# A four-layer attention and expert model on one core: the keys' projections moved into the layer norm's phase

## The chip, the cores and the metric

The kernel runs on one core of a Trainium2 chip. The metric is the device time of one execution in microseconds. Three runs of the kernel before took 2843.79, 2845.03 and 2846.02 us; their median is 2845.03 us. The profile is of one further execution.

## The reference, cut to what matters

Four layers, each `x + attention(layernorm(x))` and then `x + experts(layernorm(x))`, all in f32. x and the context are 4 batches of 512 tokens of 256 numbers. Layers 0 to 2 have attention with 16 heads of 16 numbers, whose keys and values come from the context, which is the same in all layers, and whose queries come from the normalised x:

```python
q = proj(layernorm(x), Wq, bq)          # (B, 16, 512, 16)
k = proj(ctx_1024, Wk, bk)
v = proj(ctx_1024, Wv, bv)
# layer 1 alone: q = apply_rope(q), k = apply_rope(k)
scores = einsum('bhqd,bhkd->bhqk', q, k) / sqrt(16)
# layer 2 alone: scores are masked
out = einsum('bhqk,bhkd->bhqd', softmax(scores), v) @ Wo.T + bo
```

Layer 3's attention has one head of 256 numbers and a path of its own, which the change doesn't touch. Nor does it touch the experts.

## The kernel before, in words

f32 products are made of three matmuls each: every operand is held as a high part (cast to fp32r) and a low part (the rest), and `product` (L79) multiplies high by high, high by low and low by high.

A heads attention (layers 0 to 2) is a series of phases with a barrier between them. In `layernorm_phase` (L204) SP loads the weights; ScalarE casts their high parts and VectorE subtracts for their low parts (L273 to L275); then for eight pairs of token tiles VectorE and GpSimd normalise (L221; every fourth tile is GpSimd's), PE transposes into PSUM, ScalarE casts the high part of xnT (L333) and VectorE takes the low part. In layer 2 a short `mask_phase` follows, which loads the fourth mask block, turns the mask into penalties on VectorE (L393) and transposes it.

`heads_attend_phase` (L441) then projects. An item is one projection of 128 rows by 512 tokens; each of the four batches has six, in the order k, k, q, q, v, v (`item`, L509). A key or query item takes 6 matmuls of 512 columns, with rope 12 (each weight also in a turned form). It then goes through ScalarE (bias, L830, then the high part, L838; with rope VectorE does three operations instead of the bias, L784 to L790), through GpSimd (the low part, L76) and to SP, which stores the high and the low part to HBM, 256 KB each (`store`, L558). There are two rooms for the full value and four for its parts; the parts lie in the tile `probs`, in which the exponentials later go, so ScalarE waits for all stores before its first exponential (L845). From HBM each group of four heads is loaded back with its rows spread over the partitions (`load_stacks`, L529: 4 DMAs for keys, 4 for queries), once all stores of that batch have landed.

PE does the first 12 items (`FIRST`), then LEAD = 36 score units (`maxima_scores`, L644; VectorE takes the row maxima of each, L772, through a ring of three PSUM banks) with one of the other 12 items behind every third of them. Then comes the main loop of 64 steps, which starts with the first exponential. Layer 1 has two PSUM rooms for items, the others four.

## Time and profile before

| | |
|---|---|
| median of three runs | 2845.03 us |
| profiled execution: its time, and the span of its instructions | 2856.05 us, 2854.2 us |
| PE busy | 2223.6 us, 78% of the span |
| VectorE busy | 1774.7 us, 62% |
| ScalarE busy | 1223.7 us, 43% |
| GpSimd busy | 833.4 us, 29% |
| the queue that SP fills | 242.11 MB, 28.1% of 16 DMA engines' span |

The profiled execution took 11.02 us more than the median of the runs. Start times count from the start of its span. Busy shares are means over stages that have different limits: the first items of the three attentions start at 38.09, 668.30 and 1728.93 us, and all that the change touches lies from some 20 us (layer 0), 21 us (layer 1) and 31 us (layer 2) ahead of these to the first exponential. The clock of PE is given as the share of full speed that was granted: 1.00 is 2.4 GHz and 0.50 is 1.2 GHz, and a mean between them is a mix of the two in time.

### The profile page before, as it was taken

The numbers are of one execution on the slowest core, as the hardware profiler recorded it, in microseconds if no ns is written. First come the engines' busy times: TensorE is split into PE (matmuls) and PEld (weight loads), VectorE is DVE, ScalarE is ACT, GpSimd is POOL, SyncE is SP. The second block draws the span as 40 slices with busy tenths as digits, with TensorE's granted clock in tenths as the row PEclk, the third lists the DMA queues.
The fourth block names the chain that finished last, engine by engine and source line by source line (L and its number), as shares of the span: only waits on it lengthen the run. The fifth ranks groups of instructions, "written<-read, shape, count | busy, mean of one in ns | idle before, by whom it ended". The sixth has DMA issues, their size and how long they took to land. (4 is left out here: it accounts for less than half of the span.)

```text
span 2854.2 us, 40332 instructions
## 1 busy us (share of the span) xinstructions
PE 2223.6 (78%) x13814; PEld 1644.7 (58%) x13818; DVE 1774.7 (62%) x3598; ACT 1223.7 (43%) x1733; POOL 833.4 (29%) x695
## 2 busy tenths in 40 slices
PE   5898639967998629999999988899635927709992
PEld 4433429965433428878787866233325926609992
DVE  4597438966796457767575774577244746716663
ACT  3476416632476424444444434566513503314440
POOL 4100333344100404334343433000244244141114
PEclk8799869988899769999999988899867968859996
DMA  4432037734331013222222324221014421044213
GB/s 141 138 100 67 16 113 231 229 102 126 106 79 38 8 55 94 84 84 84 84 89 78 89 94 142 78 59 46 6 44 164 144 68 48 25 140 144 96 52 98
DMA packets 169486, 262.72 MB, mean 92 GB/s; under 512 B 23184, under 2 KB 103465, under 8 KB 169232
## 3 DMA queue, kind: packets, MB, share of 16 engines
q1 hardware_dynamic: 161648, 242.11, 28.1%
q0 software_dynamic: 7680, 18.52, 2.3%
q8 instruction: 97, 1.59, 0.2%
q14 instruction: 61, 0.50, 0.1%
HBM read 206.20 MB, written 55.05 MB: 92 GB/s over the span
## 5 line engine op out<-in xcount | busy, mean ns | idle before, releaser
L811 ACT ACTIVATE att_probs<-att_ST 128x1024 f32<-128x1024 f32 x384 | 378.3, 1023 | 206.5 <-PE att_ST L672 103.9
L76 POOL TENSOR_TENSOR experts_W_low<-experts_raw,experts_W_high 128x768 fp32r<-128x768 f32 x136 | 251.2, 1848 | 436.6 <-ACT experts_W_high L2095 436.6
L772 DVE TENSOR_REDUCE att_M<-att_SA 128x1 f32<-128x512 f32 x512 | 318.6, 682 | 81.1 <-PE att_SA L657 79.0
L76 DVE TENSOR_TENSOR experts_hid_low<-experts_full,experts_hid_high 128x512 fp32r<-128x512 f32 x136 | 244.8, 1800 | 105.6 <-ACT experts_hid_high L2100 105.6
L657 PE MATMUL att_SA<-att_Ks,att_Qs 48*128 48x512 f32 x768 | 278.7, 514 | 20.3 <-DMA att_Qs<-qparts 8.8
L76 POOL TENSOR_TENSOR matrices_W_low<-matrices_raw,matrices_W_high 128x2048 fp32r<-128x2048 f32 x29 | 133.9, 4616 | 367.0 <-ACT matrices_W_high L1753 367.0
L81 PE MATMUL experts_Y<-matrices_W_high,experts_hT_high 128*128 128x256 f32 x768 | 226.5, 295 | 1.8 <-DVE experts_hT_low L76 1.8
L672 PE MATMUL att_ST<-att_Qs,att_Ks 50*128 50x512 f32 x768 | 188.8, 468 | 47.5 <-DMA att_Qs<-att_mT 22.2
L657 PEld LDWEIGHTS att_SA<-att_Ks,att_Qs 48*128 48x128 f32 x768 | 113.8, 194 | 185.3 <-DVE att_M L772 110.9
L709 PE MATMUL att_O<-att_probs,att_Vg 128*32 128x512 f32 x1536 | 214.5, 632 | 1.6 <-ACT att_probs L811 1.6
L83 PE MATMUL experts_Y<-matrices_W_high,experts_hT_low 128*128 128x256 f32 x768 | 214.7, 280 | 0.0
L82 PE MATMUL experts_Y<-matrices_W_low,experts_hT_high 128*128 128x256 f32 x768 | 214.5, 279 | 0.0
L768 DVE CUSTOM_DVE_ANT_0 heads_spread<-att_SA,heads_pen 128x512 bf16<-128x512 f32 x256 | 161.9, 687 | 75.5 <-PE att_SA L657 62.1
L1809 DVE CAST experts_hT_high<-experts_h 128x320 fp32r<-128x320 f32 (+1 forms) x320 | 175.3, 555 | 49.8 <-ACT experts_h L1763 48.9
L81 PE MATMUL experts_Hb<-experts_xgT_high,matrices_W_high 128*128 128x320 f32 (+1 forms) x640 | 193.1, 302 | 3.8 <-DVE experts_xgT_low L76 3.0
L82 PE MATMUL experts_Hb<-experts_xgT_low,matrices_W_high 128*128 128x320 f32 (+1 forms) x640 | 191.8, 300 | 0.0
L83 PE MATMUL experts_Hb<-experts_xgT_high,matrices_W_low 128*128 128x320 f32 (+1 forms) x640 | 191.7, 300 | 0.0
L2109 ACT ACTIVATE experts_sil<-experts_G 128x512 f32<-128x512 f32 x136 | 81.3, 598 | 243.5 <-PE experts_CB L2065 243.5
L81 PE MATMUL experts_Y<-experts_W_high,experts_hid_high 128*128 128x256 f32 x544 | 178.2, 328 | 0.0
L672 PEld LDWEIGHTS att_ST<-att_Qs,att_Ks 50*128 50x128 f32 x768 | 96.9, 196 | 127.9 <-issue 56.9
L1710 PE MATMUL experts_T<-kept_identf,experts_xg 128*128 128x128 f32 x192 | 38.6, 289 | 167.3 <-DMA experts_xg<-xg 165.9
L2095 ACT CAST experts_W_high<-experts_raw 128x768 fp32r<-128x768 f32 x136 | 113.8, 837 | 101.7 <-PE experts_Y L83 101.6
(376 smaller groups left out, 5934.0 us busy)
## 6 DMA issues: line engine op xcount, KB each, us to landing
experts_raw<-in_w_gated SPq DMA_DIRECT2D x136, 384.0 KB, 3.1
matrices_raw<-in_L_ffn_w SPq DMA_DIRECT2D x32, 1024.0 KB, 6.5
matrices_raw<-in_L_ffn_W SPq DMA_DIRECT2D x16, 1024.0 KB, 6.6
kparts<-att_probs SPq DMA_DIRECT2D x48, 256.0 KB
qparts<-att_probs SPq DMA_DIRECT2D x48, 256.0 KB
att_Ks<-kparts SPq DMA_DIRECT2D x96, 128.0 KB, 2.9
att_Qs<-qparts SPq DMA_DIRECT2D x96, 128.0 KB, 3.3
matrices_raw<-in_L_ffn_c_fc SPq DMA_DIRECT2D x8, 1024.0 KB, 6.3
```

Source lines behind the costliest of these rows:

```text
L76: return vector.tensor_tensor(pair.low, full, pair.high.bitcast(F32), ALU.subtract)
L81: nc.tensor.matmul(out, lhsT.high, rhs.high, start=start, stop=False, skip_group_check=True)
L82: nc.tensor.matmul(out, lhsT.high, rhs.low, start=False, stop=False, skip_group_check=True)
L83: return nc.tensor.matmul(out, lhsT.low, rhs.high, start=False, stop=stop, skip_group_check=True)
L657: nc.tensor.matmul(SA[:, slot, :], Qs[rows, g, j2, qt * P:(qt + 1) * P], Ks[rows, g, j2, :], start=True, stop=True).then_inc(sa_ready, 1)
L672: mm = nc.tensor.matmul(ST[:, j2, r, :], Ks[rows, g, j2, kt * P:(kt + 1) * P], Qs[rows, g, j2, :], start=True, stop=not masked)
L709: mm = nc.tensor.matmul(O[j * HS:(j + 1) * HS, :], Vg[:, g, kt, j, :], probs[:, kt % 2, j % J2, j // J2, :], start=(kt == 0), stop=(kt == ...
L768: ins = nc.vector.tensor_tensor_reduce(masked_scores[:, at % 2, :], SA[:, at % RING, :], k.pen[:, G // NG * TPB + qt, :], 1.0, 2 * NEG, AL ...
L772: ins = nc.vector.tensor_reduce(M[:, G % 2, c:c + 1], SA[:, at % RING, :], AX.X, ALU.max)
L811: nc.scalar.activation(probs[:, kt % 2, j2], ST[:, j2], ACT.Exp).then_inc(exp_done, 1)
L1809: nc.vector.tensor_copy(part(n).high, h[:, j % HR, :]).then_inc(h_high, 1)
L2095: nc.scalar.copy(W.high[:, e % NW], raw[:, e % NW]).then_inc(w_high, 1)
```

## The change

The keys of all four batches (8 items of a layer) are projected, split and stored in the norm's phase, by a new class `Keys` with two or four PSUM banks of its own. Their parts lie in the room of V, in four slots; their full values in the room of Wo, as before. PE's key item p stands ahead of the transposes of pair p. In layers 0 and 2 ScalarE does a key's bias and high part ahead of its cast for pair p; in layer 1 VectorE does the three rope operations of key p - 1 behind the low part of pair p - 2, and ScalarE its high part later. GpSimd does the low parts between and behind its normalisations. SP stores them within the phase. Wk (and Wk_turn) is split ahead of the second half's statistics.

In the attention's phase the items left are two queries of batch 0, then all eight values (`FIRST` = 10), and six queries, one behind every sixth score unit. The first value's copy on ScalarE waits for all key stores, and so does SP ahead of its first key load. The first query load waits for the two first query items' stores alone. A later use of a parts' slot waits as before.

```diff
+def keys_first(weights):
+    return {None: 0, "plain": 1, "rope": 2}[weights.keys]
+class Keys:
+    SLOTS = 4
+    def __init__(self, ph, k, w, rope):
+        self.k, self.w, self.rope = k, w, rope
+        self.banks = 2 if rope else 4
+        self.full = k.half_room
+        self.other = ph.sb("other", [P, 2, S]) if rope else None
+        room = k.V[:].rearrange("p (i s t) d -> p i s (t d)", i=2, s=self.SLOTS)
+        self.parts = Pair(room[:, 0].bitcast(F32R), room[:, 1].bitcast(F32R))
+        self.KP = ph.ps("KP", [P, 4, S])
+        self.ready, self.taken, self.turn_ready, self.full_ready, self.high, self.low = (
+            ph.sem("keys_" + n) for n in ("ready", "taken", "turn_ready", "full_ready", "high", "low"))
+    def bank(self, s, way=0):
+        return self.KP[:, s % 2 * 2 + way, :] if self.rope else self.KP[:, s % 4, :]
+    def project(self, nc, pe, s):
+        b, m = divmod(s, KD)
+        if s >= self.banks:
+            pe.wait_ge(self.taken, s - self.banks + 1)
+        for way, name in enumerate(("Wk", "Wk_turn")[:2 if self.rope else 1]):
+            for kd in range(KD):
+                mm = product(nc, self.bank(s, way), self.w.W[name][:, kd, m * P:(m + 1) * P],
+                             self.k.ctxT[:, kd, b * S:(b + 1) * S], kd == 0, kd == KD - 1)
+        mm.then_inc(self.ready, 1)
+    def turn(self, nc, dve, s):
+        m = s % KD
+        if s >= 2:
+            dve.wait_ge(self.low, s - 1)
+        f, o = self.full[:, s % 2, :], self.other[:, s % 2, :]
+        dve.wait_ge(self.ready, s + 1)
+        nc.vector.scalar_tensor_tensor(out=f, in0=self.bank(s, 0), scalar=self.w.bias["bk"][:, m:m + 1],
+                                       in1=self.w.tabs["cosk"][:], op0=ALU.add, op1=ALU.mult).then_inc(self.turn_ready, 1)
+        nc.vector.scalar_tensor_tensor(out=o, in0=self.bank(s, 1), scalar=self.w.bias["bk_turn"][:, m:m + 1],
+                                       in1=self.w.tabs["sink"][:], op0=ALU.add, op1=ALU.mult).then_inc(self.taken, 1)
+        dve.wait_ge(self.turn_ready, s + 1)
+        dve.wait_ge(self.taken, s + 1)
+        nc.vector.tensor_tensor(f, f, o, ALU.add).then_inc(self.full_ready, 1)
+    def take_high(self, nc, act, s):
+        f = self.full[:, s % 2, :]
+        if self.rope:
+            act.wait_ge(self.full_ready, s + 1)
+        else:
+            if s >= 2:
+                act.wait_ge(self.low, s - 1)
+            act.wait_ge(self.ready, s + 1)
+            nc.scalar.activation(f, self.bank(s), ACT.Identity, bias=self.w.bias["bk"][:, s % KD:s % KD + 1]
+                                 ).then_inc(self.taken, 1)
+            act.wait_ge(self.taken, s + 1)
+        if s >= self.SLOTS:
+            act.wait_ge(self.k.keys_stored[s % self.SLOTS], 16 * 2)
+        nc.scalar.copy(self.parts.high[:, s % self.SLOTS], f).then_inc(self.high, 1)
+    def take_low(self, nc, pool, s):
+        pool.wait_ge(self.high, s + 1)
+        low_part(nc.gpsimd, self.parts[:, s % self.SLOTS], self.full[:, s % 2, :]).then_inc(self.low, 1)
+    def store(self, sp, s):
+        b, m = divmod(s, KD)
+        heads, tokens, slot = slice(m * 8, (m + 1) * 8), slice(b * S, (b + 1) * S), s % self.SLOTS
+        sp.wait_ge(self.high, s + 1)
+        sp.dma_start(self.k.kparts[heads, 0:DH, tokens], self.parts.high[:, slot].bitcast(F32)).then_inc(self.k.keys_stored[slot], 16)
+        sp.wait_ge(self.low, s + 1)
+        sp.dma_start(self.k.kparts[heads, DH:2 * DH, tokens], self.parts.low[:, slot].bitcast(F32)).then_inc(self.k.keys_stored[slot], 16)
...
...
                 if weights.also:
                     weights.also(sp)
+                if keys:
+                    for s in range(NP):
+                        keys.store(sp, s)
...
+                def split_weights(some):
+                    for i, (raw, pair, src) in some:
+                        dve.wait_ge(w_high, i + 1)
+                        low_part(nc.vector, pair[:], raw[:]).then_inc(w_split, 1)
                 statistics(0)
+                n_first = keys_first(weights)
+                split_weights(list(enumerate(cut))[:n_first])
                 statistics(1)
-                for i, (raw, pair, src) in enumerate(cut):
-                    dve.wait_ge(w_high, i + 1)
-                    low_part(nc.vector, pair[:], raw[:]).then_inc(w_split, 1)
+                split_weights(list(enumerate(cut))[n_first:])
+                if keys and keys.rope:
+                    dve.wait_ge(plain_loaded, 16 * len(weights.plain))
...
+                    if keys and keys.rope and p:
+                        keys.turn(nc, dve, p - 1)
...
                     normalise(nc.gpsimd, t).then_inc(fourth_ready, 1)
+                    if keys and n:
+                        keys.take_low(nc, pool, n - 1)
+                if keys:
+                    for s in range(NT // 4 - 1, NP):
+                        keys.take_low(nc, pool, s)
...
+                if keys:
+                    pe.wait_ge(w_split, keys_first(weights))
                 for p in range(NT // 2):
+                    if keys:
+                        keys.project(nc, pe, p)
                     pe.wait_ge(xn_ready, p + 1)
...
+                if keys:
+                    act.wait_ge(plain_loaded, 16 * len(weights.plain))
                 for p in range(NT // 2):
+                    if keys and not keys.rope:
+                        keys.take_high(nc, act, p)
+                    elif keys and p >= 2:
+                        keys.take_high(nc, act, p - 2)
                     act.wait_ge(turned, p + 1)
                     nc.scalar.copy(k.xnT.high[:, :, p * 2 * P:(p + 1) * 2 * P], TP[:, p % 4]).then_inc(high, 1)
...
-           for n in ["Wk", "Wv", "Wq"] + (["Wk_turn", "Wq_turn"] if rope else [])}
+           for n in (["Wk", "Wk_turn", "Wq", "Wq_turn", "Wv"] if rope else ["Wk", "Wq", "Wv"])}
+    w.keys = "rope" if rope else "plain"
...
-        ITEMS = 6
-        FIRST = 2 * ITEMS
-        EVERY = LEAD // (B * ITEMS - FIRST)
+        FIRST = KD + 2 * B
+        ITEMS = FIRST + (B - 1) * KD
+        EVERY = LEAD // (ITEMS - FIRST)
         SLOTS = 4
...
-            b, i = divmod(p, ITEMS)
-            if i < 4:
-                return QK[i // 2], i % 2, b, 4 * b + i
-            return "v", i - 4, b, 2 * b + i - 4
+            if KD <= p < FIRST:
+                return "v", p - KD
+            return "q", p if p < KD else p - 2 * B
 
         def item_behind(n):
 
             q, after = divmod(n, EVERY)
-            return FIRST + q if after == EVERY - 1 and FIRST + q < B * ITEMS else None
+            return FIRST + q if after == EVERY // 2 else None
 
...
-        def load_stacks(eng, b, g):
-            for i in range(2):
-                eng.wait_ge(stored[i], 16 * 2 * (b + 1))
+        def load_keys(eng, b, g):
             load_stack(eng, Ks, k.kparts, ((0, 0, 2), (2, 0, 1)), k_loaded, b, g)
-            for i in range(2, 4):
-                eng.wait_ge(stored[i], 16 * 2 * (b + 1))
+
+        def load_queries(eng, b, g):
+            for m in range(KD):
+                s = b * KD + m
+                eng.wait_ge(stored[s % SLOTS], 16 * 2 * (s // SLOTS + 1))
...
+                for slot in range(Keys.SLOTS):
+                    sp.wait_ge(k.keys_stored[slot], 16 * 2 * (KD * B // Keys.SLOTS))
+                sp.wait_ge(ones_set, 1)
+                load_keys(sp, 0, 0)
+                for m in range(KD):
+                    store(m)
+                load_queries(sp, 0, 0)
+                for g in range(1, NG):
+                    load_keys(sp, 0, g)
+                    load_queries(sp, 0, g)
+                for s in range(KD, 2 * KD):
                     store(s)
-                sp.wait_ge(ones_set, 1)
-                for g in range(NG):
-                    load_stacks(sp, 0, g)
-                    store(SLOTS + 2 * g)
-                    store(SLOTS + 2 * g + 1)
                 place_maxima(0)
-                for s in range(3 * SLOTS, 4 * SLOTS):
+                for s in range(2 * KD, B * KD):
                     store(s)
                 for needed, src in o.loads:
...
-                        nc.scalar.copy(k.V[:, t:t + 2, :], bank).then_inc(v_taken, 1)
+                        for slot in range(Keys.SLOTS if i == 0 else 0):
+                            act.wait_ge(k.keys_stored[slot], 16 * 2 * (KD * B // Keys.SLOTS))
+                        nc.scalar.copy(k.V[:, 2 * i:2 * i + 2, :], bank).then_inc(v_taken, 1)
...
+                for s in range(KD):
                     low(s)
                 nc.gpsimd.memset(Vg[:], 0.0).then_inc(v_set, 1)
                 pool.wait_ge(v_set, 1)
                 nc.gpsimd.memset(Vg[:, :, :, :, DH:DH + 1], 1.0).then_inc(v_set, 1)
                 pool.wait_ge(v_set, 2)
-                for s in range(SLOTS, 2 * SLOTS):
-                    low(s)
                 pool.wait_ge(v_taken, 2)
                 for g in range(NG):
                     copy_values(g)
-                for s in range(2 * SLOTS, 3 * SLOTS):
+                for s in range(KD, KD + 2):
                     low(s)
                 for G in range(NGB):
                     split_maxima(G)
                     if G == 0:
-                        for s in range(3 * SLOTS, 4 * SLOTS):
+                        for s in range(KD + 2, KD * B):
                             low(s)
...
+        k.half_room = o.raw[:].rearrange("p (i g) d -> p i (g d)", i=2)
+        k.keys_stored = [ph.sem(f"keys_stored{i}") for i in range(Keys.SLOTS)]
```

The names in the rows below are those of the built program: att_Ks and att_Qs are the stacks that are loaded, kparts and qparts the tensors in HBM, att_SA the ring of score banks, att_ST and ln_att_KP the items' banks, heads_Wo_raw the full value of an item.

SP in layer 0, at the first loads, before:

```order
L565 DMA qparts<-att_probs 8x16x512
L525 DMA att_Ks<-kparts 32x2x512
L525 DMA att_Ks<-kparts 16x2x512
L525 DMA att_Ks<-kparts 32x2x512
L525 DMA att_Ks<-kparts 16x2x512
L525 DMA att_Qs<-qparts 16x2x512
L525 DMA att_Qs<-qparts 32x2x512
L525 DMA att_Qs<-qparts 16x2x512
L525 DMA att_Qs<-qparts 32x2x512
L563 DMA kparts<-att_probs 8x16x512
L565 DMA kparts<-att_probs 8x16x512
```

and now, from the end of the norm's phase:

```order
L306 UNCONDITIONAL_BRANCH
L650 UNCONDITIONAL_BRANCH
L635 DMA att_Ks<-kparts 32x2x512
L635 DMA att_Ks<-kparts 16x2x512
L635 DMA att_Ks<-kparts 32x2x512
L635 DMA att_Ks<-kparts 16x2x512
L673 DMA qparts<-att_probs 8x16x512
L675 DMA qparts<-att_probs 8x16x512
L673 DMA qparts<-att_probs 8x16x512
L675 DMA qparts<-att_probs 8x16x512
L635 DMA att_Qs<-qparts 16x2x512
L635 DMA att_Qs<-qparts 32x2x512
```

Before, the first query load stood behind the stores of two key and two query items, and stores stood between the loads of the next groups. Now the key load is the first of the phase, and two query stores stand ahead of the first query load.

VectorE in layer 1, in the first rounds of the score units (TENSOR_REDUCE is the row maximum of a unit, the three others are the rope of one item), before:

```order
L772 TENSOR_REDUCE att_M<-att_SA 128x1 x3
L784 SCALAR_TENSOR_TENSOR heads_Wo_raw<-att_ST,proj_w_bk,proj_w_cosk 128x512
L786 SCALAR_TENSOR_TENSOR att_other<-att_ST,proj_w_bk_turn,proj_w_sink 128x512
L790 TENSOR_TENSOR heads_Wo_raw<-heads_Wo_raw,att_other 128x512
L772 TENSOR_REDUCE att_M<-att_SA 128x1 x3
L784 SCALAR_TENSOR_TENSOR heads_Wo_raw<-att_ST,proj_w_bk,proj_w_cosk 128x512
L786 SCALAR_TENSOR_TENSOR att_other<-att_ST,proj_w_bk_turn,proj_w_sink 128x512
L790 TENSOR_TENSOR heads_Wo_raw<-heads_Wo_raw,att_other 128x512
```

and now:

```order
L888 TENSOR_REDUCE att_M<-att_SA 128x1 x4
L901 SCALAR_TENSOR_TENSOR heads_Wo_raw<-att_ST,proj_w_bq,proj_w_cosq 128x512
L903 SCALAR_TENSOR_TENSOR att_other<-att_ST,proj_w_bq_turn,proj_w_sinq 128x512
L907 TENSOR_TENSOR heads_Wo_raw<-heads_Wo_raw,att_other 128x512
L888 TENSOR_REDUCE att_M<-att_SA 128x1 x6
L901 SCALAR_TENSOR_TENSOR heads_Wo_raw<-att_ST,proj_w_bq,proj_w_cosq 128x512
L903 SCALAR_TENSOR_TENSOR att_other<-att_ST,proj_w_bq_turn,proj_w_sinq 128x512
L907 TENSOR_TENSOR heads_Wo_raw<-heads_Wo_raw,att_other 128x512
```

Six units now stand between two items instead of three, after four at the start, and all the items are queries.

VectorE in layer 1, norm's phase, from the first normalisation on, before:

```order
L221 TENSOR_SCALAR ln_att_rows_xn<-kept_x,ln_att_mean,ln_att_rstd 128x256 x5
L76 TENSOR_TENSOR ln_att_kept_xnT_low<-ln_att_tp,ln_att_kept_xnT_high 128x2x256
L221 TENSOR_SCALAR ln_att_rows_xn<-kept_x,ln_att_mean,ln_att_rstd 128x256
L76 TENSOR_TENSOR ln_att_kept_xnT_low<-ln_att_tp,ln_att_kept_xnT_high 128x2x256
L221 TENSOR_SCALAR ln_att_rows_xn<-kept_x,ln_att_mean,ln_att_rstd 128x256 x2
L76 TENSOR_TENSOR ln_att_kept_xnT_low<-ln_att_tp,ln_att_kept_xnT_high 128x2x256
```

and now:

```order
L300 TENSOR_SCALAR ln_att_rows_xn<-kept_x,ln_att_mean,ln_att_rstd 128x256 x3
L245 SCALAR_TENSOR_TENSOR heads_Wo_raw<-ln_att_KP,proj_w_bk,proj_w_cosk 128x512
L247 SCALAR_TENSOR_TENSOR ln_att_other<-ln_att_KP,proj_w_bk_turn,proj_w_sink 128x512
L251 TENSOR_TENSOR heads_Wo_raw<-heads_Wo_raw,ln_att_other 128x512
L300 TENSOR_SCALAR ln_att_rows_xn<-kept_x,ln_att_mean,ln_att_rstd 128x256 x2
L76 TENSOR_TENSOR ln_att_kept_xnT_low<-ln_att_tp,ln_att_kept_xnT_high 128x2x256
L245 SCALAR_TENSOR_TENSOR heads_Wo_raw<-ln_att_KP,proj_w_bk,proj_w_cosk 128x512
L247 SCALAR_TENSOR_TENSOR ln_att_other<-ln_att_KP,proj_w_bk_turn,proj_w_sink 128x512
L251 TENSOR_TENSOR heads_Wo_raw<-heads_Wo_raw,ln_att_other 128x512
```

Between the normalisations and the low parts, each key's three rope operations now stand.

## Rows read from the trace of the kernel before

**Rows 1.** Timeline of ScalarE (start, us, engine, line, idle): each first exponential
```profile
107.73 3.85 ACT L811 ACTIVATE att_probs<-att_ST 128x1024 f32<-128x1024 f32 x4 [8.34 <-DMA qparts<-att_probs]
...
750.31 3.85 ACT L811 ACTIVATE att_probs<-att_ST 128x1024 f32<-128x1024 f32 x4 [2.94 <-DMA qparts<-att_probs]
...
1797.49 1.28 ACT L811 ACT_TABLE_LOAD   x1 [8.99 <-DMA qparts<-att_probs]
```

**Rows 2.** Timeline of PE: first item of an attention, first score matmul
```profile
60.98 0.73 PE L657 MATMUL att_SA<-att_Ks,att_Qs 48*128 48x512 f32 x3 [4.47 <-DMA att_Qs<-qparts]
...
668.30 0.47 PE L81 MATMUL att_ST<-context_ctxT_high,proj_w_Wk_high 128*128 128x512 f32 x1 [1.67 <-PEq L227]
...
699.37 0.73 PE L657 MATMUL att_SA<-att_Ks,att_Qs 48*128 48x512 f32 x3
...
1728.93 0.77 PE L81 MATMUL att_ST<-context_ctxT_high,proj_w_Wk_high 128*128 128x512 f32 x1 [1.73 <-PEq L381]
...
1752.57 1.22 PE L657 MATMUL att_SA<-att_Ks,att_Qs 48*128 48x512 f32 x3 [4.30 <-DMA att_Qs<-qparts]
```

**Rows 3.** Timeline of SP: stores and the query load, start and issue time
```profile
50.07 1.52 SPq L565 DMA_DIRECT2D qparts<-att_probs  x1
...
56.96 1.71 SPq L525 DMA_DIRECT2D att_Qs<-qparts  x4
...
679.98 0.57 SPq L565 DMA_DIRECT2D kparts<-att_probs  x1
...
744.86 0.56 SPq L565 DMA_DIRECT2D qparts<-att_probs  x1
...
1737.13 0.56 SPq L565 DMA_DIRECT2D kparts<-att_probs  x1
```

**Rows 4.** Windows: busy us of PE, PEld, DVE, ACT, POOL, clock, DMA, GB/s
```profile
48.00:50.00 2.00, 2.00 (x10) 1.61 (x9) 0.00 (x0) 1.01 (x2) 1.94 (x3) 1.00 0.50 178
...
80.00:93.00 13.00, 13.00 (x31) 7.58 (x31) 5.35 (x9) 3.53 (x6) 2.57 (x2) 0.52 0.62 205
...
664.00:668.00 4.00, 1.78 (x12) 1.06 (x11) 3.81 (x8) 1.94 (x4) 0.00 (x0) 1.00 0.00 0
```

**Rows 5.** Timeline: one item's work on ScalarE, GpSimd and, with rope, VectorE
```profile
41.09 0.69 ACT L830 ACTIVATE heads_Wo_raw<-att_ST,proj_w_bk 128x512 f32<-128x512 f32 x1 [4.05 <-PE att_ST L83]
...
41.81 0.62 ACT L838 CAST att_probs<-heads_Wo_raw 128x512 fp32r<-128x512 f32 x1
...
42.51 1.28 POOL L76 TENSOR_TENSOR att_probs<-heads_Wo_raw,att_probs 128x512 fp32r<-128x512 f32 x1 [0.72 <-ACT att_probs L838]
...
672.91 0.75 DVE L784 SCALAR_TENSOR_TENSOR heads_Wo_raw<-att_ST,proj_w_bk,proj_w_cosk 128x512 f32<-128x512 f32 x1 [4.93 <-PE att_ST L83]
...
674.43 0.69 DVE L790 TENSOR_TENSOR heads_Wo_raw<-heads_Wo_raw,att_other 128x512 f32<-128x512 f32 x1
```

**Rows 6.** Timeline of VectorE: score reductions at full and at half clock
```profile
67.54 1.89 DVE L772 TENSOR_REDUCE att_M<-att_SA 128x1 f32<-128x512 f32 x3 [0.37 <-PE att_SA L657]
...
88.39 1.89 DVE L772 TENSOR_REDUCE att_M<-att_SA 128x1 f32<-128x512 f32 x3 [2.12 <-PE att_SA L657]
```

**Rows 7.** Timeline of PE, rope: two items one behind the other start here
```profile
672.71 0.40 PE L81 MATMUL att_ST<-context_ctxT_high,proj_w_Wk_high 128*128 128x512 f32 x1
...
675.51 0.39 PE L81 MATMUL att_ST<-ln_att_kept_xnT_high,proj_w_Wq_high 128*128 128x512 f32 x1
```

**Rows 8.** Timeline of layer 0 norm: weight split, normalisations, last work
```profile
25.13 0.68 DVE L76 TENSOR_TENSOR proj_w_Wk_low<-ln_att_Wk_raw,proj_w_Wk_high 128x512 fp32r<-128x512 f32 x1
...
27.31 5.10 POOL L221 TENSOR_SCALAR ln_att_rows_xn<-kept_x,ln_att_mean,ln_att_rstd 128x256 f32<-128x256 f32 x4
...
37.08 0.69 DVE L76 TENSOR_TENSOR ln_att_kept_xnT_low<-ln_att_tp,ln_att_kept_xnT_high 128x512 fp32r<-128x512 f32 x1 [0.23 <-ACT ln_att_kept_xnT_high L333]
```

**Rows 9.** Timeline of the mask phase: the fourth mask load, its landing
```profile
1719.04 0.37 SPq L367 DMA_DIRECT2D mask_rows_raw<-in_mask_Bx1xSxS_ik  x1
...
1724.86 1.23 DVE L393 TENSOR_SCALAR heads_pen<-mask_rows_raw 128x2048 bf16<-128x2048 int32 x1 [3.57 <-DMA mask_rows_raw<-in_mask_Bx1xSxS_ik]
```

64 lines of the change are left out of this document (34 added, 30 removed).

## The prediction

> **What bounds the kernel now.** Read first the three rows of ScalarE's first exponentials: before each it sat idle on stores of queries, 8.34, 2.94 and 8.99 us [rows 1]. Everything that the change touches lies ahead of these rows, and the main loop behind them keeps its instructions; so what each row moves by, the time moves by. Then read where the time ahead of them goes: in layer 0 the norm's last work ends at 37.77 [rows 8], the first score matmul waits until 60.98 for the query load [rows 2], and 46.75 us later comes the exponential. In layer 1 it is 668.30, 699.37, 750.31 (31.07 and 50.94 us), in layer 2 1728.93, 1752.57, 1797.49 (23.64 and 44.92 us) [rows 1, 2]. In layer 0 and 2 the second stretch is set by transfers: stores alone move 178 GB/s, a store of 262,144 bytes each 1.47 us [rows 4], and 24 of the 32 stores, with the loads, stand in it. In layer 1 VectorE sets it.
>
> **Prices, each from a row.** An item without rope takes 0.69 + 0.62 us on ScalarE and 1.28 on GpSimd, with rope from 672.91 to 675.12 = 2.2 on VectorE [rows 5]. A rope item takes PE 675.51 - 672.71 = 2.80 us at full clock [rows 7], 4.41 for the first one at 668.30, mostly at half [rows 2, 7]; a plain one half of it, 1.40. Three score units take VectorE 1.89 us and, with a plain item behind them, 1.89 + 0.37 = 2.26 at full and 1.89 + 2.12 = 4.01 at half clock [rows 6]. A lone store's landing is seen from 744.86 to 750.31, 5.4 us after SP issues it [rows 1, 3]; a backlogged one from 50.07 to 56.96, 6.9 us [rows 3]. From the query load's issue to the first score takes 60.98 - 56.96 = 4.0 us [rows 2, 3].
>
> **Layer 0's norm phase.** The first key needs Wk split, which now comes about 2 us ahead of the 25.13 of [rows 8]; PE, ScalarE: first high part near 28. The second half's statistics come 2.2 us later, and with them GpSimd's normalisations, which began at 27.31 and take 5.10 / 4 = 1.28 each [rows 8]. Two of them stand ahead of the first low part: 29.5 + 2 x 1.28 + 1.28 = 33.4. From there ScalarE paces it: 0.69 + 0.62 for the key and 0.6 for xnT's cast, with hand-overs 2.05 a pair, against PE's 1.40 + 0.6 (12 transposes took 1.78 us [rows 4]). High part 2 is at 37.1, 7 at 47.3, the last low part at 48.6, where the norm alone ended at 37.77. But 15 stores follow the one at 28, two every 2.05 us, and drain in 1.47 each, from 2 us behind the issue: 35.4 + 22 = 57.4, landed near 58.2. SP holds some four undrained stores, so the phase ends near 52.
>
> **Layer 0's attention phase.** SP loads the keys at 58.2, then issues four query stores, long ready; they drain behind the load (about 2 us) in 5.9 us and are landed near 68.5. The query load adds 4.0: first score at 72.5, 11.5 later than 60.98. PE's eight values (11.2 us) are done before that; ScalarE's wait at the first value costs nothing, since four banks hold PE's work until 58.2. Then 36 units with six items: six units and an item take 3.78 + 0.3 = 4.1 us, the last projection ends after 24.6 us, at 97.1. ScalarE 1.4, GpSimd 1.3, landing 5.4: first exponential at 105.2 against 107.73, **2.5 us earlier**. SP's other work fits: six loads in 10.8 to 15 us, twelve stores x 1.47 = 17.6 end within 1 us of that. 28.8 us of transfers gone from this stretch buy that little, as a chain of hand-overs takes its place.
>
> **Layer 2.** The norm is layer 0's, 1679.7 us later; keys are landed at 1737.9. The fourth mask load, whose landing took 1724.86 - 1719.04 = 5.8 us [rows 9], now queues behind them in the same queue, and is landed at about 1741; 4.1 us behind it the phase ended before (1728.93 [rows 2]): items start at 1745.1, 16.2 later. The second item's low store follows the phase's start by 1737.13 - 1728.93 = 8.2 us [rows 2, 3], landing (four in a row) 6, load 4.2: first score 1763.5. Then 24 + 2.7 + 5.4: 1795.6 against 1797.49, **1.9 earlier**.
>
> **Layer 1.** In the norm's phase PE is the bound: twelve matmuls and four transposes, 2.80 + 0.6 = 3.4 us for each of eight pairs, from about 656 (first at half clock, to 660.5): 684.7; the last low part, rope 2.2, high, GpSimd, issue: 692. VectorE's share of a pair, 2.2 + 0.6 + 0.5, stays just under PE's. So 23.7 us later than 668.30. The second item's low store comes 679.98 - 668.30 = 11.7 us into the phase [rows 2, 3]; 5.4 for landing, 4.0 for the load: first score at 713.1, against 699.37. Eight values end on PE near 711. Now the score units: PE can be only three units ahead of VectorE. Before, it refilled the ring during the rope's 2.2 us and began the next item at once; three units and an item took about 3.9 us, with VectorE full. With six units between items, PE reaches the sixth only when VectorE ends the third: 2.05 + 1.89 + 0.3, then the item's 2.80, in all 7.1 us, in which VectorE needs 3.78 + 2.05 = 5.8 and waits 1.2. First round 6.4, five more at 7.1: 41.9, high and low part 1.9, landing 5.4: 762.3 against 750.31, **12 later**.
>
> **Clock.** PE now works in pieces in this stretch. When it stalled in layer 0 before, the granted clock was 0.52, nearly all half, through 80 to 93 us with PE full [rows 4]. At half clock a plain round is 5.65 instead of 4.1, a rope round 9.6. I add 3 us for two or three such rounds over the layers; its ends are 0 and 28 (all rounds, 7.7 + 7.7 + 12.5).
>
> **Sum.** -2.5 - 1.9 + 12 + 3 = +10.6: 2856.05 becomes 2866.6 for a profiled execution, and since that stood 11.0 above the median of 2845.03, **2855.6 us**. The price of a key's stall on a slot (ScalarE waits from the fifth on) is nothing: slot 3 is landed at 46.5, wanted at 46.6; without that cover a pair costs 2.94 instead of 2.05, below 1 us in all. Added keys' operations run beside each other; their cover is gone at the bound engine only, counted above.
>
> **A page weighed.** The 0.5 share of the DMA engines at 178 GB/s [rows 4] says that stores are not at the engines' limit. The Trainium skill, "DMA: Bandwidth & Descriptors", "Anatomy of one DMA", fits a transfer as 2.0 us and its bytes by 436e3 a microsecond, 2.6 us for such a store, if one takes its GpSimd-issued fit for SP. The row of 5.4 speaks against it. By its rule six landings on the path would be 2.8 us shorter each, and the sum -6. As for transposes, 664 to 668 had PE on twelve of them alone at a clock of 1.00 [rows 4]. The same skill, "TensorE: Matmul & The Clock Gate", "Part 4: PE-mode transpose", says that transposes don't bring the full clock; by it layer 1's norm phase could stay half, which is the second rival's upper end.
>
> **Rivals.**
> - *Faster: stores land sooner.* The row's 5.4 us has another store and 0.5 MB of Wo near it. If a store lands in 3.4 us (as a load's 4.0 with its four issues suggests) and drains with less company, layers 0 and 2 get their scores 4 to 5 us and the exponential 6 to 8 us sooner, layer 1 loses 6 to 8 instead of 12: -9 - 8 + 7 = -10, 2835. It decides for faster if layer 1 loses less than layers 0 and 2 gain. Against it: two rows agree on 5.4 to 6.9.
> - *Much slower: half clock.* All rounds at half: +28 + 7.6 = 2881; with layer 1's norm phase at half too (8 x 2.65 = 21) 2902. For it: the 13 us at 0.52. Against: projections fill PE as before.
> - *No change.* Layer 1's ring costs less than my 1.2 us a round and its norm phase ends near 688: 5 instead of 12, and no clock loss, sum 0 to 1: 2845. The keys' moving would then only trade places with the old transfers.
>
> **Chances.** Forecast 0.42, half clock 0.2, no change 0.17, faster 0.21. What this kernel's measurement tells from no change is about 0.2%, 5.7 us. Faster 0.21, same 0.17, slower 0.62. The range leaves a tenth on either side: below it most of the faster case, above it the last of half clock: 2835 to 2882; the forecast's own is 2850 to 2865.
>
> **What would show it.** Right: first score near 72.5 and exponential near 105 in layer 0; in layer 1 first item near 692, exponential near 762, VectorE idle on the items' matmuls about 1.2 us a round; in layer 2 the mask's landing behind the key stores and the first item near 1745. Wrong: a phase end in layer 0 before 49, a landing under 4 us, a clock of 0.5 through the score rounds, or rounds of 5.8 us in layer 1.

## The result, and the profile after

The changed kernel is slower: 2897.90 us, the median of four runs from 2890.80 to 2900.42, against 2845.53 for the kernel before in the same comparison; the ratio is 1.0179, 95% interval 1.0158 to 1.0200. The profiled execution took 2895.54 us, its span is 2893.7. The forecast was 2855.6 and its range ended at 2882.

The page of the changed kernel, part 1 (busy us and share of the span) and the clock row of part 2:

```profile
PE 2243.8 (78%) x13814; PEld 1658.8 (57%) x13818; DVE 1776.7 (61%) x3598; ACT 1222.2 (42%) x1733; POOL 833.7 (29%) x695
PEclk7699859988699769999999997799876978959996
```

No engine got more work: the counts are those of before. PE is busy for 20 us longer with the same 13814 matmuls, VectorE for 2. So the loss must lie in PE's clock and in waits. The places of [rows 1] and [rows 2], in the changed kernel (timelines of PE and ScalarE: start, us, engine, line, what it waited for):

```profile
53.26 0.77 PE L81 MATMUL att_ST<-ln_att_kept_xnT_high,proj_w_Wq_high 128*128 128x512 f32 x1 [7.43 <-PEq L306]
...
72.35 0.73 PE L773 MATMUL att_SA<-att_Ks,att_Qs 48*128 48x512 f32 x3 [2.06 <-DMA att_Qs<-qparts]
...
116.41 3.85 ACT L928 ACTIVATE att_probs<-att_ST 128x1024 f32<-128x1024 f32 x4 [6.89 <-DMA qparts<-att_probs]
...
694.79 0.76 PE L81 MATMUL att_ST<-ln_att_kept_xnT_high,proj_w_Wq_high 128*128 128x512 f32 x1 [6.83 <-PEq L306]
...
715.18 0.73 PE L773 MATMUL att_SA<-att_Ks,att_Qs 48*128 48x512 f32 x3 [1.09 <-DMA att_Qs<-qparts]
...
779.81 3.85 ACT L928 ACTIVATE att_probs<-att_ST 128x1024 f32<-128x1024 f32 x4 [7.07 <-DMA qparts<-att_probs]
...
1794.98 0.73 PE L773 MATMUL att_SA<-att_Ks,att_Qs 48*128 48x512 f32 x3 [3.50 <-DMA att_Qs<-qparts]
...
1839.27 1.28 ACT L928 ACT_TABLE_LOAD   x1 [6.75 <-DMA qparts<-att_probs]
```

Layer 1's norm starts 4.7 us later than before (652.00 against 647.29) and layer 2's 28.5 later (1729.03 against 1700.50). With that taken off:

| us, on the time axis of before | before | forecast | measured |
|---|---|---|---|
| layer 0: first score, first exponential | 60.98, 107.73 | 72.5, 105.2 | 72.35, 116.41 |
| layer 1: first item, first score, first exponential | 668.30, 699.37, 750.31 | 692, 713.1, 762.3 | 690.1, 710.5, 775.1 |
| layer 2: first item, first score, first exponential | 1728.93, 1752.57, 1797.49 | 1745.1, 1763.5, 1795.6 | 1746.7, 1766.5, 1810.7 |

Up to the first score the forecast is within 3 us in every layer. From there to the first exponential it misses by 11.4, 15.4 and 12.2 us, of which 11.1, 12.6 and 12.0 lie between the first score and the end of the last item. The windows of these stretches (us, busy time of PE, weight loads, VectorE, ScalarE, GpSimd, then the granted clock, DMA share, GB/s):

```profile
72.00:98.00 26.00, 22.75 (x51) 12.20 (x51) 14.58 (x25) 5.22 (x8) 4.56 (x7) 0.61 0.65 136
724.00:756.00 32.00, 24.89 (x60) 15.61 (x61) 19.18 (x32) 1.85 (x3) 4.77 (x7) 0.68 0.25 71
1795.00:1832.00 37.00, 33.60 (x73) 17.56 (x73) 22.04 (x70) 7.31 (x12) 7.02 (x8) 0.58 0.56 130
```

The clock is at half for most of the time. One round of layer 1 on PE shows how (six score units, then an item of twelve matmuls, of which the first and last stand here):

```profile
729.07 0.73 PE L773 MATMUL att_SA<-att_Ks,att_Qs 48*128 48x512 f32 x3
732.11 1.99 PE L773 MATMUL att_SA<-att_Ks,att_Qs 48*128 48x512 f32 x3 [2.31 <-DVE att_M L888]
734.02 0.79 PE L81 MATMUL att_ST<-ln_att_kept_xnT_high,proj_w_Wq_high 128*128 128x512 f32 x1
734.62 0.63 PE L82 MATMUL att_ST<-ln_att_kept_xnT_low,proj_w_Wq_high 128*128 128x512 f32 x1
...
738.77 0.40 PE L83 MATMUL att_ST<-ln_att_kept_xnT_high,proj_w_Wq_turn_low 128*128 128x512 f32 x1
739.10 0.73 PE L773 MATMUL att_SA<-att_Ks,att_Qs 48*128 48x512 f32 x3
```

Three units run in 0.73 us, at full clock; PE waits 2.31 us for VectorE; the next three take 1.99, and the item's matmuls last 0.63 instead of 0.40, until the last ones are fast again. The item takes 5.1 us instead of the 2.80 of [rows 7], and the round 10.0 us (729.07 to 739.10). The first round of this layer still ran at full clock and took 7.64 us (items at 716.89 and 724.53), with the same wait of 2.31 us in it.

### The profile page after: what moved, and what is told of

It is laid out like the page before. It is cut to its first block and busy times, and to the rows that moved or that the text cites. A ratio compares the mean times of both kernels' runs of the same rounds, so it can differ in the third digit from the quotient of the medians.

```text
span 2893.7 us, 40282 instructions
## 1 busy us (share of the span) xinstructions
PE 2243.8 (78%) x13814; PEld 1658.8 (57%) x13818; DVE 1776.7 (61%) x3598; ACT 1222.2 (42%) x1733; POOL 833.7 (29%) x695
## 5 line engine op out<-in xcount | busy, mean ns | idle before, releaser
L773 PE MATMUL att_SA<-att_Ks,att_Qs 48*128 48x512 f32 x768 | 291.3, 527 | 34.5 <-DVE att_M L888 18.2
```

Of the source, the lines that this page charges most:

```text
L773: nc.tensor.matmul(SA[:, slot, :], Qs[rows, g, j2, qt * P:(qt + 1) * P], Ks[rows, g, j2, :], start=True, stop=True).then_inc(sa_ready, 1)
```

## The experiments

All ratios are to the kernel before, run on the same chip beside each kernel. Times of layers are of the profiles.

| run | median us | ratio, 95% interval |
|---|---|---|
| e1 thrown-away matmul behind each unit | 2927.53 | 1.0280, 1.0262 to 1.0299 |
| e2 items behind every third unit | 2860.02 | 1.0043, 1.0030 to 1.0057 |
| e3 layer 1 as before | 2869.91 | 1.0070, 1.0044 to 1.0097 |
| e4 four mask blocks | 2896.23 | 1.0175, 1.0155 to 1.0195 |
| e5 thrown-away matmuls in the waits | 2861.47 | 1.0048, 1.0032 to 1.0065 |
| e6 e2 with stores first | 2849.41 | 0.9995, 0.9984 to 1.0007 |
| e7 e6 and e4 | 2846.53 | 0.9987, 0.9977 to 0.9998 |
| e8 e7, matmuls in the last units | 2838.60 | 0.9959, 0.9942 to 0.9975 |
| e9 e7, keys' loads early | 2853.08 | 1.0012, 1.0001 to 1.0024 |
| e10 e9 and e8's matmuls | 2844.33 | 0.9984, 0.9972 to 0.9995 |
| e11 before, matmuls at the end | 2831.74 | 0.9935, 0.9915 to 0.9955 |
| e12 e7, matmuls at the end | 2826.04 | 0.9932, 0.9911 to 0.9953 |
| e13 before, small matmuls | 2829.21 | 0.9940, 0.9919 to 0.9961 |
| e14 after, small matmuls | 2879.68 | 1.0115, 1.0093 to 1.0137 |
| e15 e7, small matmuls | 2831.64 | 0.9943, 0.9921 to 0.9965 |

**e1, the clock or the ring.**

```diff
+                def fill(count):
+                    for _ in range(count):
+                        nc.tensor.matmul(O[:], w.W["Wq"].high[:, 0, 0:P], k.xnT.high[:, 0, 0:S], start=True, stop=True)
                 for n in range(LEAD):
                     maxima_scores(n)
+                    fill(2 if rope else 1)
```

> The changed kernel with one thrown-away matmul of 512 columns (two with rope) behind each of the 36 score units, into the bank of the output sums, which nobody reads before the main loop. Theory A, the clock: in the changed kernel PE waits for VectorE in each round of six units, the granted clock falls to 0.50, and the item behind runs at half speed (six matmuls 0.43 us apart instead of 0.23). Then the thrown-away work, which costs PE 6 x 0.23 us a round, makes rounds shorter: 6.4 to about 4.3 us in layers 0 and 2, 10.1 to about 7.2 in layer 1, first exponential 10 to 15 us earlier in each layer, about 2863 in all against 2898. Theory B, the ring: six units and an item take what they take because PE can be only three units ahead, whatever the clock. Then rounds get longer by six matmuls, 1.4 to 2.6 us each, and the time goes to 2920 or more.

It took 2927.53 us, as the ring theory had it, but for a reason of its own. Its windows of layer 0 and layer 1:

```profile
72.00:128.00 56.00, 56.00 (x98) 26.63 (x97) 23.10 (x34) 6.53 (x10) 7.04 (x8) 0.56 0.38 85
730.00:790.00 60.00, 58.46 (x242) 36.48 (x240) 30.63 (x48) 8.21 (x14) 10.85 (x16) 1.00 0.37 99
```

In layer 1 the clock was 1.00 throughout, but PE itself was the bound: a unit and two thrown-away matmuls took it 1.09 us. In layer 0 PE was busy for all 56 us and the clock still stood at half. So the run decides nothing on the ring, and it shows that here a busy PE alone did not bring the clock back.

**e5, the same question put better.**

```diff
                     maxima_scores(n)
+                    if n and n % EVERY == 0:
+                        fill(7 if rope else 3)
```

> The changed kernel with thrown-away matmuls of 512 columns only where PE waits for the ring in each round, behind the third unit that follows an item: seven in layer 1, three in layers 0 and 2. In the run with a thrown-away matmul behind every unit, a unit and two of these took PE 1.09 us at full clock, where they were reckoned at 0.7, since each change between the units' 48 rows and 128 rows costs some 0.2 us; so that run had PE as its bound and didn't decide. Here there are two such changes a round. Theory A (the wait drops the clock, and the item behind it pays): granted clock near 1.00 in the rounds, rounds of layer 1 from 10.1 down to about 7.4 us, of layers 0 and 2 from 6.4 down to 4 to 4.5; first exponential some 13 us earlier in layer 1 and some 10 in each of the others, about 2865. Theory D (the clock is low here for another reason, and PE's idle time has nothing to do with it): clock stays near 0.6, each round is as long or longer, 2900 to 2920.

2861.47 us, 36 less than the changed kernel, by work that is thrown away. Windows of layers 0, 1 and 2:

```profile
84.00:100.00 16.00, 15.45 (x52) 8.14 (x52) 13.19 (x23) 4.62 (x8) 5.65 (x7) 1.00 0.37 118
732.00:756.00 24.00, 21.73 (x73) 13.49 (x73) 16.80 (x28) 1.85 (x3) 3.86 (x3) 0.93 0.22 58
1768.00:1804.00 36.00, 36.00 (x80) 19.58 (x80) 20.14 (x65) 6.53 (x10) 7.06 (x8) 0.50 0.48 119
```

and one round of layer 0 at full clock, from item to item on PE (the low-part matmuls left out):

```profile
91.20 0.50 PE L81 MATMUL att_ST<-ln_att_kept_xnT_high,proj_w_Wq_high 128*128 128x512 f32 x1
...
92.00 0.39 PE L81 MATMUL att_ST<-ln_att_kept_xnT_high,proj_w_Wq_high 128*128 128x512 f32 x1
...
92.78 0.73 PE L777 MATMUL att_SA<-att_Ks,att_Qs 48*128 48x512 f32 x3
93.44 0.97 PE L752 MATMUL att_O<-ln_att_kept_xnT_high,proj_w_Wq_high 128*128 128x512 f32 x3
94.34 1.41 PE L777 MATMUL att_SA<-att_Ks,att_Qs 48*128 48x512 f32 x3
95.68 0.50 PE L81 MATMUL att_ST<-ln_att_kept_xnT_high,proj_w_Wq_high 128*128 128x512 f32 x1
```

A round is 95.68 - 91.20 = 4.48 us where the clock is 1.00, against 6.35 in the changed kernel, though three more matmuls stand in it; one of layer 1 is 7.64 (items at 736.62 and 744.26), as long as the changed kernel's first. The first exponential comes at 110.11 in layer 0 (6.3 sooner), and 121.5 us behind the norm's start in layer 1 instead of 127.8 (6.3 less). In layer 2 the clock stayed at 0.50 although PE was busy for all 36 us, and nothing was won (110.7 us from the norm's start to the first exponential, 110.2 without the thrown-away matmuls). So filled waits go with the full clock in two layers of three; what lets it stay low once it has fallen is open. And not all of the 36 us belong here, as e13 and e14 will show.

**e2, the spacing.**

```diff
-        EVERY = LEAD // (ITEMS - FIRST)
+        EVERY = 3
-            return FIRST + q if after == EVERY // 2 else None
+            return FIRST + q if after == EVERY // 2 and FIRST + q < ITEMS else None
+                store(KD)
                 for g in range(1, NG):
                     load_keys(sp, 0, g)
                     load_queries(sp, 0, g)
+                    for s in range(KD + 2 * g - 1, min(KD + 2 * g + 1, B * KD)):
+                        store(s)
                 place_maxima(0)
```

(GpSimd's low parts of all but the last item go ahead of the first split of maxima.)

> The changed kernel with its six query items behind every third of the first 18 score units instead of behind every sixth of 36; the last 18 units have none. Stores stand between the loads of the groups. Theory A (PE idles between items, clock half): rounds of three units and an item are 2.3 to 4 us without and about 3.9 with rope, as in the kernel before, so the last item ends 14 to 24 us behind the first score instead of 38 to 50, and its landing is hidden behind 18 units of 0.63 us each: first exponential of layer 0 at 98 to 108 us instead of 116.4, of layer 1 about 20 us earlier than now, 2850 in all or below. Theory C (the landing of query stores is the bound, not PE): ScalarE still waits 7 us on stores ahead of each first exponential and the gain is under 10 us.

2860.02 us, 38 less. From the first score to the start of the last item's last matmul it is 17.5, 22.9 and 18.6 us instead of 35.1, 54.2 and 35.5. In layer 1 PE has hardly a wait left there (busy for 22.96 of 23.15 us from 710.85 on) and the clock is 1.00; in layers 0 and 2 it is as full, and the clock is 0.71 and 0.66. But the first exponential of layer 0 comes only at 108.93, at the far end of what was expected. SP's timeline says why:

```profile
92.59 0.84 SPq L673 DMA_DIRECT2D qparts<-att_probs  x1
93.48 1.64 SPq L675 DMA_DIRECT2D qparts<-att_probs  x1
95.16 3.54 SPq L635 DMA_DIRECT2D att_Ks<-kparts  x4
98.81 1.76 SPq L635 DMA_DIRECT2D att_Qs<-qparts  x4
100.61 0.57 SPq L673 DMA_DIRECT2D qparts<-att_probs  x1
101.22 0.58 SPq L675 DMA_DIRECT2D qparts<-att_probs  x1
101.85 2.46 SPq L657 DMA_DIRECT2D att_Qs<-att_mT  x2
```

The last item's low part was ready at 92.2, and its stores (100.61 and 101.22) stood behind those of another item and the key and query loads of a group. The bound had moved to SP's queue.

**e6, the stores ahead of loads that nobody wants yet.**

```diff
+                for g, last in ((1, KD + 1), (2, KD + 3), (3, B * KD)):
+                    for s in range(KD if g == 1 else KD + 2 * g - 3, last):
+                        store(s)
+                    if g == 3:
+                        place_maxima(0)
+                    load_keys(sp, 0, g)
+                    load_queries(sp, 0, g)
```

> Items behind every third of the first 18 units, as in the run before, with another order in SP: the queries' stores go ahead of the loads that nobody wants yet (one store, loads of group 1, two stores, loads of group 2, three stores, the first maxima's placing, loads of group 3). In the run before, the last item's parts were ready at 92.2 us in layer 0 and stored from 100.6, behind two group loads whose issue took 3.4 us each, and the maxima were placed at 101.9; the first exponential waited for that until 108.9 though VectorE was through with its 36 units at 101.5. Theory: SP's queue was the last bound; now the last store is issued near 94, landed near 100, and the exponential comes near 102 in layer 0, and 6 to 8 us earlier in layers 1 and 2 too: 2860 - 20 = 2840, level with or a little below the kernel before. Rival: the transfers themselves (12 stores of 1.47 us and six loads) fill the queue, whatever their order; then the gain is under 6 us.

2849.41 us, 10.6 less than e2 and level with the kernel before, half of what was expected. Layer 0's first exponential came at 106.17 instead of 108.93; the last store was issued at 98.15 instead of 101.22, not at 94: the transfers fill the queue too.

**e4 and e7, room for four mask blocks** (`SLOTS = 4` in `MaskRows`, in the changed kernel and in e6).

> The changed kernel with room for all four mask blocks, all loaded at the start of layer 2's norm phase; no load stands behind the key stores. In the profile the fourth block was asked for at 1763.69 and VectorE waited for it until 1771.1; the first item came at 1775.2. If that load is on the path, as forecast, the first item comes 4 to 5 us earlier after the start of the layer, and so do the first score and the first exponential: about 2893. Rival: 4 MB of masks ahead of the key stores in the same queue make these land as much later, and nothing is gained: 2898.

The load and the wait in the changed kernel, on SP and VectorE:

```profile
1760.41 1.24 SPq L278 DMA_DIRECT2D kparts<-heads_V  x1
...
1763.69 0.39 SPq L479 DMA_DIRECT2D mask_rows_raw<-in_mask_Bx1xSxS_ik  x1
...
1771.12 1.23 DVE L505 TENSOR_SCALAR heads_pen<-mask_rows_raw 128x2048 bf16<-128x2048 int32 x1 [5.19 <-DMA mask_rows_raw<-in_mask_Bx1xSxS_ik]
```

In e4 the first item came 43.0 us behind the first statistics instead of 46.2, and the first exponential 3.7 us sooner: the load was on the path. The medians, 2896.23 and 2897.90, cannot show so little.

> The same with room for all four mask blocks. In the run with this room alone, layer 2 had 43.0 us from the first statistics to the first item against 46.2, and the first exponential 3.7 us earlier. The two edits touch different stretches, so this one should bring the same 3 to 4 us on top: about 2836. Rival: nothing on top.

2.9 us less than e6; the two intervals overlap.

**e3, layer 1 alone put back** (layer 1 runs the projection and attention of the kernel before).

> Layers 0 and 2 as in the changed kernel, layer 1 wholly as in the kernel before. In the profiles layer 1's stretch from the norm's start to the first exponential grew by 24.8 us with the change, layer 2's by 13.2, layer 0's by 8.7, and about 7 of these 46.7 came back in the main loops. Theory: the losses are local and add up, so this kernel takes 2898 - 25 = 2873, with 20.9 to 31 as bounds for the step. Rival: what layer 1 lost is a shared cost (a slower clock that lasts, transfers), then it is 2885 or more.

2869.91 us, 28 less: the losses add up layer by layer, as expected. From the norm's start to the first exponential layer 1 takes 100.7 us in its profile, 127.8 in the changed kernel and 103.0 in the kernel before.

**e8, e9 and e10, three attempts at a faster order.** e8 adds `if n >= 18 and n % 3 == 2: fill(3)` to e7; e9 loads the keys of groups 1 to 3 ahead of the first query load; e10 is both.

> The same as the last one, with three thrown-away matmuls behind every third of the last 18 score units, which have no item. In those PE needs 0.24 of the 0.63 us that VectorE takes a unit, and in the run with items behind every third unit the clock was 0.50 at the start of the main loop and the steps took 4.2 instead of 2.8 us for the first 20 us. Theory A: PE kept busy, the clock stays at 1.00 into the main loop: the first exponential comes when it did, and the steps behind it are short at once, 5 us less for each layer, about 2822. Rival: the clock doesn't stay up, the thrown-away matmuls at half clock take PE 3.5 us for every 1.9 of VectorE, and it costs up to 10 us a layer.

> The kernel of e7 (items behind every third unit, stores first, four mask blocks) with the keys' loads of groups 1 to 3 issued right behind the query stores of batch 0, ahead of the first query load; in e6 SP stood idle from 62 to 67.4 us in layer 0, waiting for these stores to land. In e6 SP was still the last bound: its key load of group 2 took 4.1 us to issue at 86.5, the last store went out at 98.2 and the maxima at 99.5, the exponential came at 106.2, while VectorE was through near 101. Theory: with three key loads out of the way the last store goes out near 92 and the exponential comes near 101 to 102 in layer 0 and 3 to 4 us sooner in the others; the first score comes up to 2 us later, as 1.5 MB of keys stand ahead of its load. In all 5 to 10 us: 2838. Rival: the key loads delay the landing of the first query load by as much as they save, no gain: 2846.

> The same with the three thrown-away matmuls behind every third of the last 18 units, as in e8. e8 took 8 us less than e7, but its profile had the main loops begin at a clock of 0.50 in layers 0 and 1 just as without, so the way by which it gained is not what was expected of it. If the matmuls themselves bring the gain, this one takes 5 to 8 us less than e9, about 2831; if e8's gain was chance in where the clock fell, it takes what e9 takes or more.

e9 won nothing, as its rival said, and even lost a little (its interval lies above that of e7): in layer 0 the first score came at 75.50 instead of 71.68 and the first exponential at 105.56 instead of 105.57, and layer 1 took 107.1 us from the norm's start to the first exponential instead of 103.0. e8 and e10 took 8 and 9 us less than the kernels without the matmuls, but the start of the main loops was no faster in e8, and layer 1's first exponential came 109.6 us behind the norm's start instead of 103.0: the gain lay elsewhere.

**e11 and e12, thrown-away matmuls at the end** (`fill(4 if rope else 14)` ahead of the wait for the last items' banks, in the kernel before and in e7).

> The kernel before with thrown-away matmuls (14, with rope 4) behind the last item, where PE waits for the last stores before the main loop. In its profile the first 22 us of layer 0's main loop ran at a granted clock of 0.50, and some 10 and 7 us of the others. If PE's idle time ahead of the loop is what drops the clock, this one starts the loops at a higher clock and takes 5 to 10 us less than the kernel before, about 2840. If the clock at the loop's start hangs on what the loop itself does first (four exponentials, one after the other, before PE has work), nothing changes: 2847 to 2850.

> The kernel of e7 (keys in the norm's phase, items behind every third unit, stores first, four mask blocks) with the thrown-away matmuls of e11 behind the last score unit: 14, with rope 4. e11 took the kernel before from 2848 to 2832. If this gain is one of the clock that has nothing to do with the order of the work, the same edit brings 10 to 16 us here, 2846 - 13 = 2833, and both orders of the work come out level again. If the gain in the kernel before hung on its own rounds staying at full clock, which these matmuls can't reach, there is little of it here: 2842 to 2847.

Both gained, 16 and 20 us. But in e11 layer 1's experts, where no instruction was changed, took 614.5 us instead of 634.2. PE's timeline of the kernel before and then of the changed one shows what was there:

```profile
1214.32 0.28 PE L83 MATMUL experts_Y<-experts_W_high,experts_hid_low 128*128 128x256 f32 x1
1221.08 0.79 PE L81 MATMUL experts_G<-ln_moe_kept_xnT_high,experts_W_high 128*128 x1 [6.48 <-issue]
```

```profile
1249.21 0.79 PE L81 MATMUL experts_G<-ln_moe_kept_xnT_high,experts_W_high 128*128 x1 [6.18 <-issue]
```

PE stands idle for 6.2 to 6.7 us at the turn of its loop over four chunks, released by nothing that this view shows, and does so three times: 19.5 us in all before and 19.4 after.

**e13, e14 and e15, the same number of matmuls with 64 columns instead of 512,** in the kernel before, the changed one and e7.

> e11 with its thrown-away matmuls (14, 4 with rope) cut from 512 columns to 64, so that PE gets the same number of instructions and about an eighth of the work. Theory P (the loop's pauses hang on where PE's code lies): the three idle stretches in layer 1's experts are gone as in e11, that stage takes 614 instead of 634 us, and the whole 2830 to 2834. Theory A (e11 gained by the clock): the stage stays at 634 and the whole at 2845 to 2848.

> The changed kernel with the same 64-column matmuls. Theory P: 2898 - 19 = 2879, with rounds, granted clock and first exponentials as in the changed kernel; then of the 36 us that e5 gained, 13 were the pauses. Theory A: 2895 to 2900.

> e7 with the same 64-column matmuls. Theory P: 2846.5 - 19 = 2827.5, as e12 had (2826), and the 512 columns of e12 bring nothing of their own. Theory A: 2843 to 2847. Between them, if e12's matmuls also kept the clock at 1.00 at the start of the main loops: 2832 to 2835.

All three gained 15 to 19 us. Windows over layer 1's experts, of the changed kernel and then of e14:

```profile
1085.90:1720.20 634.30, 608.95 (x3378) 508.87 (x3379) 430.61 (x412) 275.92 (x416) 250.94 (x136) 0.98 0.27 84
```

```profile
1086.60:1701.50 614.90, 601.69 (x3377) 503.98 (x3378) 430.56 (x412) 275.89 (x415) 251.03 (x136) 0.99 0.29 87
```

The same matmuls in 19.4 us less, but not because the idle stretches went: that they had added up to 19.4 us as well is chance. PE is idle for 12.1 us less (13.2 instead of 25.4) and busy for 7.3 us less. This is a turn in e14, and then the 5 us behind a turn in the changed kernel and in e14:

```profile
1246.29 0.49 PE L81 MATMUL experts_G<-ln_moe_kept_xnT_high,experts_W_high 128*128 x1 [2.57 <-POOL experts_W_low L76]
```

```profile
1249.00:1254.00 5.00, 4.79 (x11) 3.80 (x12) 0.00 (x0) 0.00 (x0) 0.00 (x0) 0.50 0.03 9
```

```profile
1246.00:1251.00 5.00, 4.71 (x21) 3.71 (x22) 0.75 (x2) 1.32 (x2) 1.07 (x2) 1.00 0.52 161
```

Behind a long stretch PE goes on at half clock, 11 matmuls in 5 us instead of 21. So a turn costs twice, by the stretch and by the clock behind it. Every run without thrown-away matmuls (before, changed, e2, e3, e4, e6, e7, e9) has three stretches of 5.3 to 7.0 us there, every run with them three of 2.2 to 2.8.

The DMA records of the traces show what happens in them. In each of the 51 turns of the 17 profiles a packet of 16,384 bytes starts on the instruction queue q8 as the chunk's last matmul ends, mostly 0.5 to 0.6 us ahead of that. In the runs with long stretches a second one starts 2.5 to 4.6 us later than that end, and PE goes on 2.4 to 3.2 us behind it (in the kernel before: packets at 1214.00 and 1218.71, PE at 1221.08). In the others PE goes on 2.7 to 3.2 us behind the first (in e14: 1243.20, 1246.29), ahead of the second. So the reading that fits is that PE waits for its own instructions, two packets in one case and one in the other, and that extra instructions ahead of the loop move where the packets' borders fall. It rests on this order in time, not on a run that moves a border alone; and in e14 the view puts the short stretches down to GpSimd's low part instead.

e14's attentions are near those of the changed kernel: first exponentials at 116.27 and 780.52 (116.41 and 779.81), and in layer 2 106.4 us behind the norm's start instead of 110.2. So most of what e11 to e15 gained lies in a stage that nobody meant to change. With the long stretches gone from both kernels the change costs what it did: 1.0115 - 0.9940 = 1.75% against 1.79%. And e5's 36 us fall apart: its experts took 621.0 us instead of 634.3, 13 us, which leaves some 24 by the medians. Its profile shows only half of that: that execution took 2868.98 us, 26.6 less than the profiled one of the changed kernel, 13.3 in the experts and 12.6 ahead of the first exponentials of layers 0 and 1. Where the other executions, with a median of 2861.47, won more is not shown.

**A version that beats both.** e12 is the fastest, 0.9932 of the kernel before and 72 us below the changed one. Most of its 19 us lie in layer 1's experts, for e13 has 0.9940 with the old order; the intervals overlap. Keys in the norm's phase with items behind every third unit are level with the old order (e6, e7), no better.

## Why the prediction was wrong, step by step

- **Norm's phase, layers 0 and 2: right.** The last low part was to end at 48.6; GpSimd's last one starts at 47.34 and takes 1.27. The keys' load was to go at 58.2 and goes at 57.07, the first query load at 68.5 and goes at 67.44, the first score at 72.5: 72.35. In layer 2 the mask's load stands behind the key stores, and the first item is 1.6 us off.
- **Norm's phase, layer 1: right.** First item 692 against 690.1, first score 713.1 against 710.5. The clock was 1.00 from 670 to 685. The rule that transposes don't bring it there (the Trainium skill, "TensorE: Matmul & The Clock Gate", "Part 4: PE-mode transpose") is not borne out by the kernel before: there PE had been idle for 40 us, did nothing but transposes from 658.81 on, at 0.50 until 662, and from 664 to 668 the clock was 1.00. In the changed kernel projections stand between the transposes.
- **A store's landing: right.** The last one is issued at 110.90, 774.11 and 1833.90, and the exponential follows 5.5, 5.7 and 5.4 us later; 5.4 was taken. The Trainium skill, "DMA: Bandwidth & Descriptors", "Anatomy of one DMA", would give an estimate of 2.6 by its fit for GpSimd-issued transfers; the trace disagrees for these.
- **The rounds and the clock: this is the step that failed.** "I add 3 us for two or three such rounds over the layers; its ends are 0 and 28." It was nearly every round. From first score to first exponential the three layers took 39.0 us more than forecast, against an upper end of 28. Some 36 of these stand in the rounds. A plain round is 6.35 us where 5.65 was reckoned at half clock and 4.1 at full: three units behind the item in 1.2, a wait of 0.4, three more in 1.9 and the item's 2.9. A rope round is 7.6 at full clock, where 7.1 was reckoned, and from the second on 9.5 to 10.6, where 9.6 was. The rival "half clock" was the case that came, at a chance of 0.2, and its own time, 2881, was too low as well. The evidence stood in the forecast: 13 us at 0.52 with PE full [rows 4], in rounds of three units. The argument against it, that projections fill PE as before, overlooked that with six units between items PE itself waits for VectorE in every round. The text had worked out VectorE's wait alone, 1.2 us a round; PE's is 2.31 us with rope and 0.4 to 0.6 without.
- **Behind the last item, layer 1: a term left out.** The sum goes from the last item's matmuls to the high and low part and the landing, 7.3 us. VectorE's three rope operations, which it prices at 2.2 us, stand between them and are missing. Measured are 10 us, and this is nearly all of the 3 us that are not in the rounds.
- **Profiled execution and median: wrong by 13.4 us.** The forecast took off 11.0 us because the profiled execution of before stood that far above its median. It was no fixed distance: the one after stands 2.4 us below its own median. Runs of the kernel before lay between 2838.59 and 2857.29 in the later comparisons, and the 2856.05 is at the upper edge. Part of that is to be seen: its layer 0 ran at 0.50 from 80 to 92, while e13, with the same instructions up to there, ran at 1.00 and was 6 us ahead at layer 1's norm (641.35 against 647.29).

The sums: 39.0 from first score to first exponential, 0.2 from the first scores (-0.15, -2.6, +2.95), less the 3 allowed and less 7.2 that came back behind the exponentials (4.0 in layer 0, 1.0 in layer 1, 2.3 from there to the end), is 29.0; 2866.6 + 29.0 = 2895.6, and the profiled execution took 2895.54. The other 13.4 us between 2855.6 and 2897.9 are the last point. One figure beside the sum has no source: the 28.8 us of transfers said to be gone from layer 0's stretch; twelve stores fewer at 1.47 us are 17.6, and no term uses it.

That the rounds ran at half clock, and what that cost, is read from the traces. That PE's waits are what lowered the clock is supported in layer 1 by e5 and by e2, in layer 0 by e5 alone, and in layer 2 by neither: PE was full there in both, at 0.50 and 0.66. Without rope PE's waits within a round are short; in layer 0 the clock had fallen with the first item (matmuls of 0.63 us from 74.94 on), behind idle stretches of 2.06 and 0.55 us. The waits are the likeliest reading in layer 1; in layers 0 and 2 what kept the clock low stays open.

## What to carry to other kernels

Spreading filler work over a stretch that another engine paces is not free: fewer items between the same waits leave PE idle in each round, and here the item behind then ran at half the clock, so price such rounds at both clocks and forecast with the slow one. Put the work that ends in a store as early as it will go, and put that store ahead of every load that nobody wants yet. Before crediting an edit with a gain, compare the stages that it did not touch: here a few thrown-away matmuls moved one such stage by 19 us, and would have passed for a proof of the clock theory. And split such a gain into idle and busy time before naming its cause.
